# Graph attention and expert layer: two exponentials before the last head stores, coefficient transposes among the head products, head rows loaded apart and in two pieces

**Profiler page.** One profiled execution on the slowest core, in us unless ns is written; L12 is line 12 of the kernel. 1 busy time (PEld: TensorE's weight loads), 2 busy tenths in 40 slices (PEclk: granted clock), 3 DMA queues, 4 the chain that ended last, 5 costly groups with the idle time before them and its releaser, 6 DMA issues.

```text
span 1382.2 us, 18230 instructions
## 1 busy us (share of the span) xinstructions
PE 1271.5 (92%) x6729; PEld 1071.3 (78%) x6729; DVE 1017.4 (74%) x2075; ACT 539.7 (39%) x1127; POOL 119.4 (9%) x123
## 2 busy tenths in 40 slices
PE   3899899999999989999999899999999995899993
PEld 2544466665555569999999899998999995889893
DVE  6999688899999949989899688877344346545430
ACT  4222276641111134454645455546111111546451
POOL 3100000000000000000000000000000001345451
PEclk9999999999999999999999999999999996899996
DMA  8100411012334332214130743305543434688865
GB/s 233 44 1 1 155 36 49 23 48 72 117 101 149 109 92 60 70 48 129 49 127 23 245 148 122 121 0 158 129 123 86 127 96 123 188 234 187 221 124 145
DMA packets 94750, 148.94 MB, mean 108 GB/s; under 512 B 33450, under 2 KB 63482, under 8 KB 94598
## 3 DMA queue, kind: packets, MB, share of 16 engines
q1 hardware_dynamic: 72273, 111.84, 26.6%
q0 software_dynamic: 7040, 22.50, 7.9%
q10 hardware_dynamic: 15348, 13.44, 3.1%
HBM read 107.55 MB, written 44.05 MB: 110 GB/s over the span
## 4 chain that ended last, share of the span: by engine, by line
PE 67%; DVE 13%; DMA 7%; ACT 4%; issue 4%; POOL 3%; ACTq 1%; SPq 1%; POOLq 0%; DVEq 0%
PE PS L763 25%; PE PS L838 13%; PE PS L662 13%; PE PS L689 3%; DVE put L1273 3%; DMA wslot<-token_weights,weightI 2%; PE PS L881 2%; PE PS L883 2%; PE PS L635 2%; PE PS L882 2%; ACT wjunk L934 2%; DMA W<-in_L_gnn_W_ah_dram 1%; DVE pick L1272 1%; DVE pr L1395 1%; PE PS L749 1%
## 5 line engine op out<-in xcount | busy, mean ns | idle before, releaser
L763 PE MATMUL PS<-hs,pr 125*125 125x193 f32 x2400 | 405.2, 331 | 14.9 <-DVE pr L1395 13.9
L763 PEld LDWEIGHTS PS<-hs,pr 125*125 125x125 f32 x2400 | 396.4, 190 | 20.7 <-DVE pr L1395 14.7
L662 PE MATMUL PS<-W,x1T 128*125 128x384 f32 x720 | 242.7, 488 | 0.7 <-ACT x1T L960 0.7
L1395 DVE SCALAR_TENSOR_TENSOR pr<-ex,CT 125x1250 f32<-125x1250 f32 x120 | 174.8, 1457 | 33.4 <-ACT ex L1040 31.3
L1040 ACT ACTIVATE ex<-tt,as 125x1250 f32<-125x1250 f32 x120 | 157.7, 1341 | 103.0 <-DVE tt L1387 102.6
L662 PEld LDWEIGHTS PS<-W,x1T 128*125 128x125 f32 x720 | 132.2, 188 | 84.3 <-ACT x1T L960 1.4
L1387 DVE SCALAR_TENSOR_TENSOR tt<-uB,as,vB 125x1250 f32<-125x1250 f32 x120 | 181.7, 1516 | 8.2 <-DMA vB<-uv_rows 8.2
L1352 DVE CUSTOM_DVE_ANT_0 junk<-asB,NEG 125x1250 bf16<-125x1250 f32 x120 | 167.3, 1461 | 0.3 <-DVE as L1369 0.3
L1485 DVE TENSOR_TENSOR EBl<-EBs,EBh 128x375 fp32r<-128x375 f32 x60 | 32.8, 550 | 99.5 <-ACT EBh L1094 99.1
L635 PE MATMUL PS<-xnT,W 128*128 128x417 f32 (+1 forms) x216 | 91.1, 526 | 6.5 <-DMA W<-in_L_gnn_W_ah_dram 6.5
L983 ACT ACTIVATE hsbuf<-PS 125x384 f32<-125x384 f32 x60 | 29.2, 486 | 164.5 <-PE PS L662 164.3
(11 more groups left out here) (212 smaller groups left out, 1819.6 us busy)
## 6 DMA issues: line engine op xcount, KB each, us to landing
W1s<-in_L_ffn_W_dram SPq DMA_DIRECT2D x8, 1536.0 KB, 10.5
h_rows<-hsbuf ACTq DMA_DIRECT2D x60, 187.5 KB
hs<-h_rows SPq DMA_DIRECT2D x12, 937.5 KB
emb_t<-embT SPq DMA_DIRECT2D x6, 1875.0 KB, 13.3
EBs<-emb_t SPq DMA_DIRECT2D x60, 187.5 KB, 3.0
asB<-logit_rows SPq DMA_DIRECT2D x12, 625.0 KB, 4.1
uB<-uv_rows SPq DMA_DIRECT2D x12, 625.0 KB
vB<-uv_rows SPq DMA_DIRECT2D x12, 625.0 KB
```

The costliest lines, as they stand in the source:

```text
L662: mm = pe.matmul(PS[0:T, 6 + i % 2, 0:HALF], x1T[:, k, t * T:(t + 1) * T], W[b][:, k, c * HALF:(c + 1) * HALF], start=(k == 0), stop=(k == ...
L763: mm = pe.matmul(PS[0:T, b, r * 256:r * 256 + CP], pr[u % DEPTH][:, dt * T:(dt + 1) * T], hs[head % 2][:, st, :], start=(st == 0 and r == ...
L1395: v.scalar_tensor_tensor(out=pr[u % DEPTH][:, :], in0=ex[u % DEPTH][:, :], scalar=3.0e38, in1=CTf[:, st * CW:st * CW + N], op0=ALU.min, op ...
```

**Starting point.**

| what | value |
| --- | --- |
| time, median of 3 runs | 1388.61 us (1386.87 to 1389.17) |
| profiled execution, its own time | 1383.93 us |
| its span | 1382.2 us |
| PE (TensorE matmuls) busy | 1271.5 us, 92% |
| DVE busy | 1017.4 us, 74% |
| ACT (ScalarE) busy | 539.7 us, 39% |
| chain that ended last: PE, DVE, DMA | 67%, 13%, 7% of the span |
| aggregation matmuls (L763), 2400 of 327 ns | 25% of the chain |
| head products (L662), 720 | 13% of the chain |

**Computes.**

```python
x1 = relu(layernorm(x) @ W_ah + b_ah)                 # 1250 x 768
def gat_conv(x, src, dst, W, a_src, a_dst, b):        # three of these, all on x1
    h = (x @ W).reshape(N, H, C)                      # N = 1250, H = 4, C = 192
    as_n = (h * a_src).sum(-1)
    ad_n = (h * a_dst).sum(-1)
    e = leaky_relu(as_n[src] + ad_n[dst], 0.2)
    m = segment_max(e, dst)
    p = exp(e - m[dst])
    s = segment_sum(p, dst)
    alpha = p / (s[dst] + 1e-16)
    return segment_sum(alpha[:, :, None] * h[src], dst).reshape(N, H * C) + b
xs = [relu(gat_conv(x1, src, dst, W, a_s, a_d, b)) for W, a_s, a_d, b in layers]
x = x + relu(concatenate(xs, axis=1) @ W_out + b_out)
x = x + experts(layernorm(x))                         # top 2 of 8 experts, limited capacity
```

**Patch.** Four things are moved. The first two exponentials come before the last two head stores on ScalarE, where one came after the last. The transposes of the second layer's coefficients come after 54 of the 60 half tiles of head products, where they came after the first aggregation unit; their stores move with them. Those of the third layer come after unit 71, where they came after unit 72. The SP queue loads a head's rows in two pieces, of 112 and 13 partitions, and it issues them before the coefficients and no longer behind the wait for the store of the layer's coefficients (for the first head of the third layer, before that store itself).

```diff
@@ -331,7 +331,7 @@
         MASK_PASSES = 2
         H_COUNTED = H_FIRST + -(-PASSES[NG] // KT)
         H_MASKED = H_FIRST + -(-(PASSES[NG] + MASK_PASSES * NT) // KT)
-        UV0_AT = 38
+        UV0_AT, UV1_AT = 38, 54
         UNITS = HEADS_ALL * NT
         ROUTED = NT - 2
         RESULT_RUNS = 160
@@ -345,7 +345,7 @@
         LOGIT_BANKS = (2, 3, 5)
         M2 = HEADS * NT
         M2_BEFORE = 22
-        UV2_STEP = M2_STEPS + 6
+        UV2_STEP = M2_STEPS + 5
         PAIR_GROUPS = [(0, 4), (4, 8), (8, NT)]
 
         def row(ap):
@@ -411,13 +411,18 @@
                 sp.wait_ge(s_uvr, 3 * (l + 1))
                 sp.dma_start(uv_rows[l * 2 * HEADS:(l + 1) * 2 * HEADS, :], UVr[:, :]).then_inc(s_uvd, 16)
 
-            def load_head(head):
-                l, h = divmod(head, HEADS)
+            def load_head_rows(head):
                 q = head % 2
                 if head >= 2:
                     sp.wait_ge(s_pu, DEPTH + (head - 1) * NT)
+                for p in (slice(0, WIDE), slice(WIDE, T)):
+                    sp.dma_start(hs[q][p, :, 0:C], h_dram[head].rearrange("(t p) c -> p t c", p=T)[p, :, :]
+                                 ).then_inc(s_hs[q], 16)
+
+            def load_head_uv(head):
+                l, h = divmod(head, HEADS)
+                q = head % 2
                 sp.wait_ge(s_uvd, 16 * (l + 1))
-                sp.dma_start(hs[q][:, :, 0:C], h_dram[head].rearrange("(t p) c -> p t c", p=T)).then_inc(s_hs[q], 16)
                 for k, buf in enumerate((uB, vB)):
                     r0 = l * 2 * HEADS + k * HEADS + h
                     sp.dma_start(buf[q][:, :], uv_rows[r0:r0 + 1, :].broadcast_to([P, N])).then_inc(s_hs[q], 16)
@@ -436,19 +441,21 @@
 
             for q in range(4):
                 sp.wait_ge(s_hd[q], 16 * (2 * NT // 4))
-            load_head(0)
+            load_head_rows(0)
+            load_head_uv(0)
             for j in range(2 * HEADS, 2 * HEADS + 2 + M2_BEFORE // NT):
                 load_row(j)
+            store_uv(1)
             for q in range(4):
                 sp.wait_ge(s_hd[q], 16 * (HU // 4))
             sp.wait_ge(s_h, HU)
-            load_head(1)
+            load_head_rows(1)
+            load_head_uv(1)
             for head in range(2, HEADS_ALL):
-                if head == 2:
-                    store_uv(1)
+                load_head_rows(head)
                 if head == 2 * HEADS:
                     store_uv(2)
-                load_head(head)
+                load_head_uv(head)
                 if head % 2 == 0 and head >= 4:
                     store_pair(head // 2 - 2)
                 if head == 2 * HEADS:
@@ -735,10 +742,16 @@
                 h_half(i)
                 i += 1
             uv_transposes(0, 0)
+            pe.sem_inc(s_pu, DEPTH)
+            while i < UV1_AT:
+                h_half(i)
+                i += 1
+            pe.wait_ge(s_uvr, 3)
+            uv_transposes(1, 0)
             while i < HU:
                 h_half(i)
                 i += 1
-            pe.wait_ge(s_uvr, 3)
+            pe.wait_ge(s_uvr, 6)
 
 
             def pair_transposes(pair, k):
@@ -749,11 +762,10 @@
                         mm = pe.transpose(PS[:, 5 + q, (t - t0) * T:(t - t0 + 1) * T], emb[:, t, k * P:(k + 1) * P],
                                           ident[0:T, 0:T])
                     mm.then_inc(s_tr, 1)
-            pe.sem_inc(s_pu, DEPTH)
             for u in range(UNITS):
                 head, st = divmod(u, NT)
                 if st == 0:
-                    pe.wait_ge(s_hs[head % 2], 48 * (head // 2 + 1))
+                    pe.wait_ge(s_hs[head % 2], 64 * (head // 2 + 1))
                     pe.wait_ge(s_ones, head % 2 + 1)
                 pe.wait_ge(s_p, u + 1)
                 for dt in range(NT):
@@ -768,9 +780,6 @@
                 mm.then_inc(s_pu, 1)
                 if u == 0:
                     pe.wait_ge(s_he, HU)
-                    uv_transposes(1, 5)
-                if head == 2 and st == 3:
-                    pe.wait_ge(s_uvr, 6)
                 if head % 2 == 0 and head >= 2 and 3 <= st < 6:
                     pair_transposes(head // 2 - 1, st - 3)
                 if u == UV2_STEP:
@@ -1029,7 +1038,10 @@
             for i in range(stored, UV0_AT):
                 h_store(i)
             uv_store(0, 0)
-            for i in range(UV0_AT, HU - 3):
+            for i in range(UV0_AT, UV1_AT):
+                h_store(i)
+            uv_store(1, 0)
+            for i in range(UV1_AT, HU - 2):
                 h_store(i)
 
 
@@ -1038,9 +1050,9 @@
                 if u >= DEPTH:
                     act.wait_ge(s_p, u - DEPTH + 1)
                 act.activation(ex[u % DEPTH][:, :], tt[u % DEPTH][:, :], ACT.Exp, bias=as2[:, u:u + 1]).then_inc(s_ex, 1)
-            for i in range(HU - 3, HU):
+            for i in range(HU - 2, HU):
+                exponential(i - (HU - 2))
                 h_store(i)
-            exponential(0)
 
             def head_store(head):
                 for dt in range(NT):
@@ -1065,14 +1077,12 @@
             act.wait_ge(s_bl, 16 * LAYERS)
             for u in range(UNITS):
                 head, st = divmod(u, NT)
-                if u >= 1:
+                if u >= 2:
                     exponential(u)
                 if st == 1 and head >= 1:
                     head_store(head - 1)
                 if head % 2 == 0 and head >= 2 and 5 <= st < 8:
                     pair_store(head // 2 - 1, st - 5)
-                if u == 1:
-                    uv_store(1, 5)
                 if u == UV2_STEP + 1:
                     uv_store(2, 5)
             head_store(HEADS_ALL - 1)
@@ -1379,7 +1389,7 @@
             def exponent(u):
                 head, st = divmod(u, NT)
                 if st == 0:
-                    v.wait_ge(s_hs[head % 2], 48 * (head // 2 + 1))
+                    v.wait_ge(s_hs[head % 2], 64 * (head // 2 + 1))
                 if u == 2:
                     v.wait_ge(s_h, HU)
                 if u >= DEPTH:
```

**Predicted.** TensorE was taken to set the time, one 3.27 us aggregation unit after another, except where DVE's products or loads come late. Seam 3.0 plus head 8 4.7 gave 7.7 us off 1388.6: 1380.9 us, range 1378.3 to 1384.0.

**Outcome.** The kernel now needs 1.0% less time.

The changed kernel takes 1373.14 us (median of 4 runs, 1371.45 to 1374.58) against 1387.74 us for the kernel before, run beside it: a ratio of 0.9895, 95% interval 0.9883 to 0.9907, or 14.6 us less. The direction was forecast, and the size was not: 7.7 us were expected.

What follows compares the result with a forecast made beforehand.

Steps and rivals of the forecast that it cites:

- first term: Seam between head products and aggregation: early exponentials and moved transposes bring unit 4 from 515.89 to 512.9, 3.0 us saved.
- The unit at 512.9: Aggregation after the seam: unit 4 was forecast to start at 512.9 us, against 515.89 before.
- Second term: Head 8: rows issued some 10 us earlier, store 3.3 us earlier; removes all 4.69 us of TensorE's wait.
- Both exponentials fit between two half tiles: ScalarE before the last head stores: half tiles are 3.87 us apart, so no head product waits.
- two gaps before units 2 and 3: Start of aggregation: DVE's sums, products and one neighbour maximum limit these units, leaving two gaps of about 1 us.
- The seam's saving is carried through: After the seam: the 3.0 us saved is carried on because ends of heads follow TensorE.
- the coefficients of head 8 come before they are wanted: Head 8: coefficients should land near 771, some 4 us ahead of the sum that wants them at 775.2.
- The split: Loads of a head's rows: pieces of 112 and 13 matter little, since other heads have their rows in time.
- The contrary case: Head 8: slow 13-row piece makes coefficients land 10 us later, early exponentials delay head stores; about 1392 us; slower 0.03.

**Why the prediction was right in direction and wrong in size.**

**The main cause.** The change removes two stretches in which TensorE stood idle, and with each the stretch at half clock that followed it. The first was 3.84 us long, at the seam between head products and aggregation, ahead of unit 0. The second was 4.69 us long, ahead of unit 78, where DVE waited for the coefficients of head 8, the first head of the third layer. The matmuls behind each idle stretch ran at a granted clock of 0.50 (1.2 GHz): unit 0 took 6.46 us against 3.27 us for a unit at full clock, 3.2 us extra, and the six units from unit 78 took 22.62 us against 19.6, 3.0 us extra. By the end of the aggregation the changed kernel is 13.76 us ahead in the trace, and the medians differ by 14.6 us. With the first exponential put back behind the last head store and the second layer's transposes behind unit 0, it lost 6.2 us; with the rows in one piece and head 8's loads in their old order it lost 8.8 us. When matmuls without use filled the two idle stretches of the kernel before, unit 0 took 3.50 us and the six units 20.11 us at a granted clock of 1.00, though they waited for the same products. So it was the standing idle that cost the clock. The Trainium skill, in "TensorE: Matmul & The Clock Gate", Part 1, says the same of the cause: "the default state is throttled, and activity releases the throttle"; the trace agrees, with 0.50 behind the two idle stretches and 1.00 in the same units when they were filled.

**Where the sum failed, first term.** The prediction said the seam saves 3.0 us because unit 4 moves from 515.89 to 512.9. The unit at 512.9 was right: unit 3 started at 509.60, and one unit of 3.27 us later is 512.87. But the start at 515.89 us in the timeline of the kernel before was misread: what starts there is unit 3, behind units 0, 1 and 2 at 500.65, 508.00 and 511.71. The count comes out one too high if unit 0's 6.46 us are taken for two units, though the prediction itself says that 20 matmuls make a unit. Like with like, unit 3 moved from 515.89 to 509.60, 6.29 us. Read rightly, the timeline showed that unit 0 ran at half speed.

**Second term.** The prediction priced the late coefficients of head 8 at TensorE's idle time, 4.69 us. It left out the 3.0 us of slow matmuls behind it. Both terms missed the same thing: 3.0 + 4.7 us, with 3.2 and 3.0 us of half clock added, makes 13.9 us, and the trace shows 13.76. That the idle time of the aggregation matmuls fell by 8.2 us, near the 7.7 forecast, is partly chance, since the 3.0 came from the misread row.

**What held.** Both exponentials fit between two half tiles without holding up a head product: no idle time stands before unit 0 in the changed kernel. DVE does leave two gaps before units 2 and 3, 0.65 us each where about 1 us was forecast. The seam's saving is carried through to the end of the aggregation. And the coefficients of head 8 come before they are wanted, with no wait of DVE on them in that stretch. Of the seam's parts it is the early exponentials that bring this: with the second layer's transposes alone put back behind unit 0 the kernel took 1372.07 us, as the changed kernel.

**The split.** The prediction said that cutting a head's rows into pieces of 112 and 13 partitions matters little and that the order does the work. The time agrees with the first half only because the order is there too: with one piece in the early order the kernel took 1373.49 us, with two pieces in the old order 1374.51, and with one piece in the old order 1381.97. So either one alone removes the wait. One piece of 125 partitions kept 0.29 of the DMA engines' time busy, at 84 GB/s, and the SP queue needed 6.68 us to issue the load directly behind it; the two pieces by themselves reached 0.76, at 171 GB/s, and with the old order the issue directly behind them took 0.34 us. That the issue waits for the piece ahead of it fits these numbers; by what mechanism, no run shows. The Trainium skill, in "DMA: Bandwidth & Descriptors", section "Why a DMA increments its semaphore by 16 and not by 1", has the rule for the share: a copy runs on the largest number of engines, up to 16, that divides the slowest dimension of its source and of its destination, here the partitions. By it 125 partitions get 5 of 16 engines, an estimated share of 0.31, and 112 get all 16; the measured 0.29 agrees with the first, and the 0.76 of the two pieces together lies far above it.

**The contrary case.** The prediction's strongest way to a slower kernel was that the 13-partition piece moves so slowly that it holds up the coefficients behind it. That did not occur: the coefficients of head 8 were issued in 0.34 us each, and DVE did not wait for them.

**What stays open.** From the end of the aggregation the profiled executions lie 13.76 us apart, and 12.5 us at the end of the span. In the expert stage single gathers differ by more than a microsecond (5.93 us before, 7.46 after for one of them), which these runs don't explain. The medians, 14.6 us apart, don't show a loss there. And filling the idle stretches of the kernel before gave back 3.7 us by the medians (1.8 to 6.7) where 6.2 were expected; only a part of the rest was traced, to a load of head 9 that came no earlier.

**What to carry to other kernels.**

Price a stretch of some microseconds in which TensorE stands idle at the idle time and at the slow matmuls behind it: look at the granted clock and the count of matmuls just after, before you sum. Here that second part was 6.2 us of some 14, behind idle stretches of 3.84 and 4.69 us; behind gaps of 0.65 us the clock stayed at 1.00. When one group's mean is above its median (331 against 327 ns over 2400 matmuls), a few of its members are far slower, and their place is worth finding. And before a load is moved, look at what stands ahead of it in its queue: a piece whose partitions spread over few DMA engines can hold up the next issue, and here either cutting it or sending it early cured that.

**What the runs showed of the hardware.**

Two things were not in the prediction. TensorE's clock fell to 0.50 for about one unit after idle stretches of 3.84 and 4.69 us, and stayed at 1.00 in the same units when useless matmuls filled the stretch, with 0.27 and 0.57 us left idle before them. The trace of the kernel before has it at two earlier places too: the 3 us of matmuls from 53.23 us, behind 3.58 us idle, had a mean granted clock of 0.52, and those from 171.26 us, behind 3.86 us idle, one of 0.65.

And an SP issue was held up directly behind a single piece of 125 partitions. In the kernel before, the first coefficient load of heads 1 to 11 took 5.72 to 6.28 us to issue (6.16 at head 8), and 13.51 us at head 9, while the large load of the output weights was under way. In the changed kernel, behind two pieces of 112 and 13, it took 0.34 to 0.48 us, and with the single piece sent some 11 us earlier 0.34 us at head 8. While the output weights were loading, the two pieces were themselves slow to issue: 3.36 us at head 9 in the changed kernel, and 10.23 us with the old order of head 8, against some 0.95 us at the other heads.

```profile
766.38 6.16 SPq L423 DMA_DIRECT2D uB<-uv_rows  x1
```
